# First cross attention of a fused two-layer kernel: context sent and scored by key halves, two gate matrices sent behind the natural context, two copies exchanged between engines

## The chip, the core and the metric

The kernel is one program on one core of a Trainium2 chip. The core has TensorE (matrix products from SBUF into PSUM), VectorE, ScalarE, GpSimd, and SyncE, which here only issues transfers (DMA). Each engine works through its own queue in order; they wait for each other by semaphores. The metric is the device time of one execution in microseconds (us). The time before is 114.51 us, the median of three runs from 114.26 to 114.81.

## The reference

The reference runs six residual blocks over `x` (4 batches x 32 rows x 128); two of them also read a context of 4 x 512 x 128. The change lies in the first, a pair of cross attentions with a gate, on y = layernorm(x):

```python
Q_char = linear(y, Wq_c, bq_c);  K_sub = linear(ctx, Wk_s, bk_s);  V_sub = linear(ctx, Wv_s, bv_s)
char2sub = softmax(Q_char @ K_sub.T * scale) @ V_sub          # 32 queries, 512 keys per batch
Q_sub = linear(ctx, Wq_s, bq_s); K_char = linear(y, Wk_c, bk_c); V_char = linear(y, Wv_c, bv_c)
sub2char = softmax(Q_sub @ K_char.T * scale) @ V_char         # 512 queries, 32 keys
sub2char = interp_linear(sub2char, 32)                        # back to 32 rows, mean of two near rows
gate = sigmoid(concat(char2sub, sub2char) @ Wg.T + bg)
x = x + gate * char2sub + (1 - gate) * sub2char
```

Behind it come a differential self attention, a mixture of experts, a second cross attention over the same context, a causal self attention and a second mixture of experts.

## The kernel before

Everything is float32, and the whole working set stays in SBUF. The 128 partitions of `x` are 4 batches x 32 rows. The order of work is written out by hand, one block of code per engine, and every wait is an explicit semaphore; no scheduler or pool moves anything. `mm` (L885) records nearly every matrix product, so in the profile most of TensorE's rows have that one line, and tiles tell them apart. A float32 product runs as two passes: a row "x2" is one product. `fill` are products of zeros between real ones.

SyncE (L289 to L307) issues the transfers in one queue: `x0`, `head` (identity, two matrices, and 75 columns of biases), `pair`, two halves of the transposed context `ctxT`, `w0` (six matrices of this block), the natural context `ctxN`, the constants `con`, and then the weights of later blocks.

The scores are `qpT` (the queries folded with both projections) against `ctxT`. A batch's 32 queries are 32 output partitions, that is one of four column groups of the array; the four batches fill bank 0 of PSUM, 512 keys wide. The halves of `ctxT` are two batches each, so products of batches 0 and 1 wait for the first transfer, those of 2 and 3 for the second. VectorE then takes the negative maximum over all 512 keys (L402), combines it with the bias term `qbk` (L405), and ScalarE takes the exponential in two halves with their sums (L780). TensorE transposes them (L994), VectorE copies them to `p0T` (L413, L415), TensorE multiplies with `ctxN` into bank 0 (16 products, `pc_mm`). GpSimd adds the two sums (L338); VectorE takes the reciprocal (L417) and scales the result to `pcN` (L427). TensorE transposes `pcN` (L1011), ScalarE copies it to `pcT` (L789).

The second attention needs only two context rows for each row of `x`, those beside the middle of its 16 (`near`, `LO`); it gives `s2`, `e2`, `pa`, `paT` and, spread over the batches, `paBD` (L431). `vcg` holds the values of that attention and their gate part, made from y and four matrices: two transposed value matrices out of `w0` and two that TensorE and ScalarE make (`hg`). GpSimd makes a negated value matrix, `W_NEG`, out of `w0` (L336).

The mix is six products: for the gate (bank 1), for the difference E (bank 2) and for the sum B (bank 7) one with `paBD` and one with `pcT` each. ScalarE takes the tanh of the gate (L791), VectorE makes `td` (L437) from it and E, and the block's result, `x` number 1 (L440), from `td` and B. Behind the six products TensorE has pieces of the second cross attention's keys (`bg`) and then the transpose of the next normalised input.

Of the kernel before, what the change touches and what calls it, by code (L numbers as in the profile page):

```python
# [1358 lines left out]
```

## Time and profile before

| | us |
|---|---|
| median of three runs | 114.51 (114.26 to 114.81) |
| profiled execution | 114.09 |
| its span | 111.9 |
| TensorE products busy in the span | 101.9 (91%) |
| VectorE busy | 65.0 (58%) |
| ScalarE busy | 49.6 (44%) |
| GpSimd busy | 11.2 (10%) |
| transfers in all | 14.2 MB |

The span is what the profiler saw of one execution, from the first to the last instruction; the execution's own time has 2.2 us around it. The clock that TensorE was granted is full speed, 1.00, throughout. TensorE's busy share includes its zero products and overlaps of passes, so it is no measure of how well it is used.

### The profile page before, as it was taken

The page shows a single profiled execution, that of the slowest core. Times are in us where ns is not written, and L with a number is a line of the kernel's source. Part 1 is how long each engine was busy: PE and PEld are TensorE (multiplying, and loading weights), DVE is VectorE, ACT ScalarE, POOL GpSimd, SP SyncE. Part 2 cuts the span into 40 slices and gives each one's busy share as a digit, 9 for nine tenths or more (in the row PEclk, how much of TensorE's full clock was granted, in tenths as well). Part 3 has the DMA queues.
Part 4 walks back from the last instruction along what each step waited for, and adds up shares of the span by engine and source line. Part 5 has one row for each costly group of instructions (what it writes and reads, how often), then busy time and mean ns, then how long its engine had stood idle before and what let it go on. Part 6 is the DMA issues. An engine that isn't in the chain of part 4 may idle for free.

```text
span 111.9 us, 2599 instructions
## 1 busy us (share of the span) xinstructions
PE 101.9 (91%) x989; PEld 85.7 (77%) x989; DVE 65.0 (58%) x206; ACT 49.6 (44%) x131; POOL 11.2 (10%) x37
## 2 busy tenths in 40 slices
PE   6999899979999999999989768989969979999991
PEld 6885697857789999999976435747956858899990
DVE  0314644876632966655556867889854684275552
ACT  5011424488263444444850969578600471042220
POOL 2401007002210100000013011010001000100000
DMA  2899999999999600000000000000000000000000
GB/s 54 245 369 415 348 359 417 416 422 426 455 430 385 266 10 3 0 0 6 0 0 0 0 0 0 6 3 0 6 0 0 0 6 0 0 0 0 0 6 23
DMA packets 3339, 14.20 MB, mean 127 GB/s; under 512 B 504, under 2 KB 1152, under 8 KB 2432
## 3 DMA queue, kind: packets, MB, share of 16 engines
q1 hardware_dynamic: 3328, 14.04, 32.1%
q8 instruction: 8, 0.13, 0.4%
q14 instruction: 3, 0.02, 0.1%
HBM read 13.98 MB, written 0.07 MB: 125 GB/s over the span
## 4 chain that ended last, share of the span: by engine, by line
PE 79%; DVE 14%; ACT 2%; issue 2%; POOL 1%; DVEq 0%; POOLq 0%
PE PS L885 71%; PE PS L1178 5%; DVE nmx L628 5%; PE PS L890 1%; PE PS L1065 1%; DVE ex L467 1%; DVE um L486 1%; ACT xe L838 1%; DVE mx L465 1%; DVE m L402 1%; DVE ctxT L638 1%; DVE ctxN L638 1%; ACT vb L762 1%; ACT e L780 1%; POOL rs L328 0%
## 5 line engine op out<-in xcount | busy, mean ns | idle before, releaser
L885 PE MATMUL PS<-yT,wab 128*128 128x128 f32 x128 | 15.8, 276 | 0.2 <-DVE yT L549 0.2
L885 PEld LDWEIGHTS PS<-yT,wab 128*128 128x128 f32 x128 | 14.9, 192 | 0.4 <-DVE yT L549 0.4
L831 ACT ACTIVATE sa<-PS,head 128x128 f32<-128x128 f32 x32 | 9.2, 367 | 12.2 <-PE PS L885 12.2
L838 ACT ACTIVATE xe<-PS,nmx 128x512 f32<-128x512 f32 x16 | 10.8, 686 | 6.5 <-DVE nmx L628 6.5
L572 DVE SCALAR_TENSOR_TENSOR hT<-PS,head,sa 128x128 f32<-128x128 f32 x32 | 9.1, 343 | 6.8 <-ACT sa L831 3.7
L885 PE MATMUL PS<-blank 128*128 128x128 f32 (+1 forms) x69 | 12.1, 313 | 1.0 <-POOL blank L315 1.0
L1178 PE MATMUL PS<-head,xe 128*128 128x128 f32 x64 | 10.0, 284 | 2.2 <-ACT xe L838 1.4
L1178 PEld LDWEIGHTS PS<-head,xe 128*128 128x128 f32 x64 | 6.8, 140 | 6.7 <-ACT xe L838 4.4
L628 DVE TENSOR_REDUCE nmx<-PS 128x1 f32<-128x512 f32 x16 | 9.9, 684 | 3.3 <-PE PS L885 3.3
L885 PEld LDWEIGHTS PS<-blank 128*128 128x128 f32 (+1 forms) x69 | 10.1, 211 | 2.2 <-POOL blank L315 1.0
L885 PE MATMUL PS<-yT,wgu 128*128 128x128 f32 x72 | 9.5, 278 | 0.2 <-DVE yT L712 0.2
L885 PEld LDWEIGHTS PS<-yT,wgu 128*128 128x128 f32 x72 | 8.7, 192 | 0.4 <-DVE yT L712 0.4
L879 ACT ACTIVATE sa<-PS 128x256 f32<-128x256 f32 x9 | 3.5, 384 | 12.1 <-PE PS L885 12.1
L328 POOL TENSOR_TENSOR rs<-mv,half 128x1 f32<-128x1 f32 x7 | 3.9, 554 | 48.3 <-DVE mv L382 44.8
L885 PE MATMUL PS<-wdn,hT 128*128 128x128 f32 x64 | 8.4, 277 | 0.0
L885 PEld LDWEIGHTS PS<-wdn,hT 128*128 128x128 f32 x64 | 7.7, 192 | 0.1
L885 PE MATMUL PS<-wdo,hT 128*128 128x128 f32 x36 | 5.4, 278 | 0.0
L767 ACT ACTIVATE kb<-PS 128x256 f32<-128x256 f32 (+1 forms) x5 | 1.9, 424 | 7.7 <-PE PS L885 7.6
L885 PEld LDWEIGHTS PS<-wdo,hT 128*128 128x128 f32 x36 | 4.7, 192 | 0.2 <-DVE hT L721 0.2
L756 ACT ACTIVATE kx<-PS,head 128x512 f32<-128x512 f32 x4 | 2.7, 687 | 4.5 <-PE PS L885 4.5
L885 PE MATMUL PS<-kx,wab 32*128 32x512 f32 x32 | 4.6, 639 | 0.1
L734 DVE SCALAR_TENSOR_TENSOR acc<-PS,oh,acc 128x128 f32<-128x128 f32 x7 | 2.4, 349 | 3.4 <-PE PS L885 3.3
(213 smaller groups left out, 172.4 us busy)
## 6 DMA issues: line engine op xcount, KB each, us to landing
wab<-in_wab SPq DMA_DIRECT2D x4, 1024.0 KB, 15.7
wgu<-in_wgu SPq DMA_DIRECT2D x1, 2304.0 KB, 25.2
wdn<-in_wdn SPq DMA_DIRECT2D x4, 512.0 KB, 16.5
wdo<-in_wdo SPq DMA_DIRECT2D x1, 1152.0 KB, 27.5
ctxT<-in_early SPq DMA_DIRECT2D x2, 512.0 KB, 5.6
ctxN<-in_ctxN SPq DMA_DIRECT2D x1, 1024.0 KB, 8.5
w<-in_w SPq DMA_DIRECT2D x1, 512.0 KB, 8.8
w<-in_w SPq DMA_DIRECT2D x1, 384.0 KB, 6.5
```

The source lines that it names most:

```text
L328: g.tensor_tensor(rs[:, k:k + 1], mv[:, n, 1:2], half[:], ALU.pow).then_inc(s["rstd"], 1)
L572: v.scalar_tensor_tensor(hT[:, e % 2, f], PS[:, ab_banks(e, f)[1], f * P:(f + 1) * P], cv(C_B1B + n), sa[:, n % 4], ALU.add, ALU.mult).the ...
L628: v.tensor_reduce(nmx[:, n:n + 1], PS[:, n % NJ, :], AX, ALU.max, negate=True).then_inc(s["nmx"], 1)
L638: v.tensor_copy(xeT[n % (2 * NJ)][:, w], PS[:, x_bank(n) if n < B * NJ - 1 else 0, w]).then_inc(s["xeT_v"], 1)
L734: last = v.scalar_tensor_tensor(acc1[:, n % 2] if n < E1N else xs[6][:], src, oh[:, 3, n - 1:n], acc1[:, (n - 1) % 2], ALU.mult, ALU.add)
L756: a.activation(kx[:, u], src, ACT.Identity, bias=cv(C_BK1)).then_inc(s["bg_out"], 1)
L767: return a.activation(kb[:, n, :, batches], src[:, :, batches], ACT.Copy)
L831: a.activation(sa[:, n % 4], PS[:, ab_banks(e, f)[0], f * P:(f + 1) * P], ACT.Silu, bias=cv(C_B1A + n)).then_inc(s["sa"], 1)
L838: a.activation(xe[:, n % 3], PS[:, n % NJ, :], ACT.Exp, bias=nmx[:, n:n + 1], accum_out=smx[:, n:n + 1]).then_inc(s["xe"], 1)
L879: a.activation(sa1[:, n % 3], PS[:, n % 4, 0:256].rearrange("p (f t) -> p f t", f=FC1), ACT.Silu).then_inc(s["sa1"], 1)
L885: return t.matmul(o, lhsT, rhs, start=start, stop=stop, skip_group_check=True)
L1178: last = t.transpose(PS[:, bank, c * P:(c + 1) * P], xe[:, n % 3, c * P:(c + 1) * P], ident)
```

## The change

The context is laid out by key halves: the first transfer of `ctxT` now brings keys 0 to 255 of all four batches, the second keys 256 to 511 of all four. The scoring runs half by half, eight products of 256 columns instead of four of 512, the first four into bank 0, the last four into bank 6; each half's maximum is taken by itself, and the two are joined with the bias by three small operations instead of one. `key_tile` and `near` find the same columns in the new layout.

The 64 columns of the experts' biases move from `head` to `con`. `w0` goes in two transfers: four matrices where it was, the two transposed value matrices behind `ctxN`. The negation on GpSimd and the `vcg` product wait for the second one.

The scaling copy `pcN` moves from VectorE to ScalarE, ahead of ScalarE's copy `vcg`; the copy `pcT` moves from ScalarE to VectorE, behind `paBD`. At the mix, the E product with `paBD` goes ahead of the gate product with `pcT`.

```diff
@@ SyncE
             for h in range(2):
-                half_ctx = slice(h * 2 * NCTX, (h + 1) * 2 * NCTX)
+                half_ctx = slice(h * B * HALF, (h + 1) * B * HALF)
                 sp.dma_start(ctxT[:, half_ctx], A["early"][:, A_CTX + half_ctx.start:A_CTX + half_ctx.stop]).then_inc(s[f"ctxT{h}_in"], 16)
-            sp.dma_start(w0[:, W_VS:W_H], A["w0"]).then_inc(s["w0_in"], 16)
+            sp.dma_start(w0[:, W_VS:W_VST], A["w0"][:, W_VS:W_VST]).then_inc(s["w0_in"], 16)
             sp.dma_start(ctxN[:], A["ctxN"]).then_inc(s["ctxN_in"], 16)
+            sp.dma_start(w0[:, W_VST:W_H], A["w0"][:, W_VST:W_H]).then_inc(s["w0t_in"], 16)
             sp.dma_start(con[:], A["con"]).then_inc(s["con_in"], 16)
@@ GpSimd
-            g.wait_ge(s["w0_in"], 16)
+            g.wait_ge(s["w0t_in"], 16)
             g.tensor_scalar(w0[:, W_NEG], w0[:, W_VST], -1.0, None, ALU.mult).then_inc(s["wneg"], 1)
             g.wait_ge(s["e0"], 2)
             g.tensor_tensor(m0[:, 4:5], m0[:, 2:3], m0[:, 3:4], ALU.add).then_inc(s["sum0"], 1)
@@ VectorE
-            v.wait_ge(s["s0_mm"], 1)
-            v.tensor_reduce(m0[:, 0:1], PS[:, 0, :], AX, ALU.max, negate=True).then_inc(s["v_step"], 1)
+            for h in range(2):
+                v.wait_ge(s["s0_mm"], h + 1)
+                v.tensor_reduce(m0[:, 6 * h:6 * h + 1], PS[:, 6 * h, 0:HALF], AX, ALU.max, negate=True).then_inc(s["v_step"], 1)
+                v.wait_ge(s["v_step"], step())
+                if h == 0:
+                    v.wait_ge(s["qbk"], 1)
+                    v.tensor_tensor(m0[:, 7:8], m0[:, 0:1], qbk[:], ALU.subtract).then_inc(s["v_step"], 1)
+                    step()
+            v.wait_ge(s["v_step"], steps[0])
+            v.scalar_tensor_tensor(m0[:, 0:1], m0[:, 6:7], qbk[:, 0:1], m0[:, 7:8], ALU.subtract, ALU.min).then_inc(s["v_step"], 1)
             v.wait_ge(s["v_step"], step())
-            v.wait_ge(s["qbk"], 1)
-            v.scalar_tensor_tensor(m0[:, 1:2], m0[:, 0:1], qbk[:, 0:1], qbk[:], ALU.subtract, ALU.add).then_inc(s["m0b"], 1)
+            v.tensor_tensor(m0[:, 1:2], m0[:, 0:1], qbk[:], ALU.add).then_inc(s["m0b"], 1)
...
-            v.wait_ge(s["r0"], 1)
-            v.wait_ge(s["pc_mm"], 1)
-            v.tensor_scalar(pcN[:], PS[:, 0, 0:P], m0[:, 5:6], None, ALU.mult).then_inc(s["pcN"], 1)
             v.transpose(paT[:], pa[:]).then_inc(s["v_step"], 1)
...
+            v.wait_ge(s["pc_turned"], 1)
+            v.tensor_copy(pcT[:], PS[:, 4, 0:P]).then_inc(s["pcT"], 1)
@@ ScalarE
             for h in range(2):
-                part = slice(h * NCTX // 2, (h + 1) * NCTX // 2)
-                a.activation(e0[:, part], PS[:, 0, part], ACT.Exp, bias=m0[:, 1:2], accum_out=m0[:, 2 + h:3 + h]).then_inc(s["e0"], 1)
+                part = slice(h * HALF, (h + 1) * HALF)
+                a.activation(e0[:, part], PS[:, 6 * h, 0:HALF], ACT.Exp, bias=m0[:, 1:2], accum_out=m0[:, 2 + h:3 + h]).then_inc(s["e0"], 1)
...
+            a.wait_ge(s["r0"], 1)
+            a.wait_ge(s["pc_mm"], 1)
+            a.activation(pcN[:], PS[:, 0, 0:P], ACT.Copy, scale=m0[:, 5:6]).then_inc(s["pcN"], 1)
             a.wait_ge(s["vcg_mm"], 1)
             a.activation(vcg[:], PS[:, 3, 0:2 * P].rearrange("p (w d) -> p w d", w=2), ACT.Copy).then_inc(s["vcg"], 1)
-            a.wait_ge(s["pc_turned"], 1)
-            a.activation(pcT[:], PS[:, 4, 0:P], ACT.Copy).then_inc(s["pcT"], 1)
@@ TensorE
-            for b in range(B):
-                if b % 2 == 0:
-                    t.wait_ge(s[f"ctxT{b // 2}_in"], 16)
-                last = mm(PS[b * L:(b + 1) * L, 0, :], qpT[:, b * L:(b + 1) * L], ctxT[:, b * NCTX:(b + 1) * NCTX])
-            last.then_inc(s["s0_mm"], 1)
+            for h in range(2):
+                t.wait_ge(s[f"ctxT{h}_in"], 16)
+                for b in range(B):
+                    last = mm(PS[b * L:(b + 1) * L, 6 * h, 0:HALF], qpT[:, b * L:(b + 1) * L],
+                              ctxT[:, (h * B + b) * HALF:(h * B + b + 1) * HALF])
+                last.then_inc(s["s0_mm"], 1)
...
             t.wait_ge(s["hg"], 1)
+            t.wait_ge(s["w0t_in"], 16)
             mm(PS[:, 3, 0:2 * P].rearrange("p (w d) -> p w d", w=2), yT[:], w0[:, W_VCT:W_H + 1]).then_inc(s["vcg_mm"], 1)
...
             gate(paBD[:], vcg[:, 1])
+            mix(E_BANK, paBD[:], vcg[:, 0])
             t.wait_ge(s["pcT"], 1)
             gate(pcT[:], w0[:, W_G]).then_inc(s["g_mm"], 1)
-            mix(E_BANK, paBD[:], vcg[:, 0])
```

How this stands in VectorE's queue, from the scores' maximum to the block's result. `m` is `m0` or `m2` (peaks and sums), `p` is `p2`, `s` is `s2`. Before:

```order
7 L402 TENSOR_REDUCE m<-PS 128x1
8 L405 SCALAR_TENSOR_TENSOR m<-m,qbk 128x1
...
13 L417 RECIPROCAL m<-m 128x1
14 L419 RECIPROCAL m<-m 128x2
15 L421 TENSOR_SCALAR p<-e,m 128x32
16 L423 SCALAR_TENSOR_TENSOR pa<-e,m,p 128x32
17 L427 TENSOR_SCALAR pcN<-PS,m 128x128
18 L428 STREAM_TRANSPOSE paT<-pa 128x32
19 L431 SCALAR_TENSOR_TENSOR paBD<-paT,con 128x128
20 L433 COPY vb<-con 128x4x4
21 L437 SCALAR_TENSOR_TENSOR td<-PS,th 128x128
```

The same stretch of VectorE's queue after:

```order
7 L404 TENSOR_REDUCE m<-PS 128x1
8 L408 TENSOR_TENSOR m<-m,qbk 128x1
9 L404 TENSOR_REDUCE m<-PS 128x1
10 L411 SCALAR_TENSOR_TENSOR m<-m,qbk 128x1
11 L413 TENSOR_TENSOR m<-m,qbk 128x1
...
16 L425 RECIPROCAL m<-m 128x1
17 L427 RECIPROCAL m<-m 128x2
18 L429 TENSOR_SCALAR p<-e,m 128x32
19 L431 SCALAR_TENSOR_TENSOR pa<-e,m,p 128x32
20 L433 STREAM_TRANSPOSE paT<-pa 128x32
21 L436 SCALAR_TENSOR_TENSOR paBD<-paT,con 128x128
22 L438 COPY vb<-con 128x4x4
23 L441 COPY pcT<-PS 128x128
```

One reduction became two with a small operation between them, one small operation became two behind them; `pcN` is gone from between `pa` and `paT`, and `pcT` stands behind `paBD`.

TensorE's queue at the mix, from the products with the natural context on. Before:

```order
24 L885 MATMUL PS<-ctxN,p0T 32x128 x16
25 L885 MATMUL PS<-w,yT 128x256
26 L1011 MATMUL PS<-head,pcN 128x128
27 L885 MATMUL PS<-w,head 128x128
28 L885 MATMUL PS<-vcg,paBD 128x128
29 L885 MATMUL PS<-w,pcT 128x128
30 L885 MATMUL PS<-vcg,paBD 128x128
31 L885 MATMUL PS<-w,pcT 128x128
32 L885 MATMUL PS<-vcg,paBD 128x128
33 L885 MATMUL PS<-w,pcT 128x128
```

And after, in the same queue:

```order
24 L893 MATMUL PS<-ctxN,p0T 32x128 x16
25 L893 MATMUL PS<-w,yT 128x256
26 L1026 MATMUL PS<-head,pcN 128x128
27 L893 MATMUL PS<-w,head 128x128
28 L893 MATMUL PS<-vcg,paBD 128x128 x2
29 L893 MATMUL PS<-w,pcT 128x128 x2
30 L893 MATMUL PS<-vcg,paBD 128x128
31 L893 MATMUL PS<-w,pcT 128x128
```

Both products with `paBD` for gate and E now stand ahead of the first with `pcT`; nothing else moved there.

## Rows read from the trace of the kernel before

**Rows 1.** The page's first line: the span of the profiled execution.

```profile
span 111.9 us, 2599 instructions
```

**Rows 2.** Chain of waits, 4 to 20 us: start us, length us, what.

```profile
11.81 0.44 DVE p0T L413
...
14.66 4.01 PE PS L885 x31
```

**Rows 3.** Timeline of TensorE's passes and weight loads (PEld), short stretches: start, length, instructions.

```profile
7.89 0.62 PE L885 MATMUL PS<-ctxT,qpT 128*32 128x512 f32 x2
...
8.34 0.92 PE L885 MATMUL PS<-ctxT,qpT 128*32 128x512 f32 x4
...
7.89 1.80 PE L885 MATMUL PS<-ctxT,qpT 128*32 128x512 f32 x8
...
8.63 0.14 PEld L885 LDWEIGHTS PS<-ctxT,qpT 128*32 128x32 f32 x4 [0.60 <-DMA ctxT<-in_early]
...
12.38 1.08 PE L885 MATMUL PS<-ctxN,p0T 128*32 128x128 f32 x32 [0.16 <-DVE p0T L413]
```

**Rows 4.** Timeline of VectorE (DVE), 9 to 22 us.

```profile
9.73 0.69 DVE L402 TENSOR_REDUCE m<-PS 128x1 f32<-128x512 f32 x1 [2.13 <-PE PS L885]
10.46 0.22 DVE L405 SCALAR_TENSOR_TENSOR m<-m,qbk 128x1 f32<-128x1 f32 x1
...
12.60 0.15 DVE L417 RECIPROCAL m<-m 128x1 f32<-128x1 f32 x1
...
13.13 0.25 DVE L423 SCALAR_TENSOR_TENSOR pa<-e,m,p 128x32 f32<-128x32 f32 x1
...
13.62 0.35 DVE L427 TENSOR_SCALAR pcN<-PS,m 128x128 f32<-128x128 f32 x1 [0.24 <-PE PS L885]
13.89 0.20 DVE L428 STREAM_TRANSPOSE paT<-pa 128x32 f32<-128x32 f32 x1
...
14.12 0.29 DVE L431 SCALAR_TENSOR_TENSOR paBD<-paT,con 128x128 f32<-128x128 f32 x1
...
16.34 0.29 DVE L440 SCALAR_TENSOR_TENSOR x<-PS,td 128x128 f32<-128x128 f32 x1 [0.15 <-PE PS L885]
...
21.45 0.42 DVE L465 TENSOR_REDUCE mx<-PS 128x8 f32<-128x256 f32 x1 [0.30 <-PE PS L885]
```

**Rows 5.** Timeline of ScalarE (ACT), 9 to 15 us.

```profile
10.71 0.47 ACT L780 ACTIVATE e<-PS,m 128x256 f32<-128x256 f32 x1 [3.56 <-DVE m L405]
...
14.13 0.38 ACT L787 ACTIVATE vcg<-PS 128x256 f32<-128x256 f32 x1 [1.70 <-PE PS L885]
...
14.41 0.27 ACT L789 ACTIVATE pcT<-PS 128x128 f32<-128x128 f32 x1
```

**Rows 6.** Timeline of GpSimd (POOL), 9 to 13 us.

```profile
9.61 0.54 POOL L336 TENSOR_SCALAR w<-w 128x128 f32<-128x128 f32 x1 [5.05 <-DMA w<-in_w]
11.82 0.19 POOL L338 TENSOR_TENSOR m<-m 128x1 f32<-128x1 f32 x1 [1.67 <-ACT e L780]
```

**Rows 7.** Timeline of SyncE's issues: start of the issue, its length.

```profile
3.04 0.43 SPq L295 DMA_DIRECT2D w<-in_w  x1
3.51 0.43 SPq L296 DMA_DIRECT2D ctxN<-in_ctxN  x1
3.99 0.67 SPq L297 DMA_DIRECT2D con<-in_con  x1
```

**Rows 8.** The page's transfers: count, KB each, us from issue to landing.

```profile
ctxN<-in_ctxN SPq DMA_DIRECT2D x1, 1024.0 KB, 8.5
...
w<-in_w SPq DMA_DIRECT2D x1, 384.0 KB, 6.5
...
pair<-in_early SPq DMA_DIRECT2D x1, 128.5 KB, 2.5
con<-in_con SPq DMA_DIRECT2D x1, 90.0 KB, 8.3
```

**Rows 9.** Busy time by stretch; last come TensorE's clock, transfer share, GB/s.

```profile
9.60:12.00 2.40, 2.24 (x38) 1.91 (x36) 1.48 (x5) 1.28 (x8) 0.72 (x2) 1.00 0.98 399
```

More of the change, by code:

```diff
@@ L29 @@
 KC = NCTX // P
+HALF = NCTX // 2
 H, DH = 16, 8
@@ L37 @@
 R = NCTX // L
-LO = R // 2 - 1
 EPS = 1e-5
@@ L45 @@
 (C_BKS, C_BQC, C_BVS, C_BQS, C_BKC, C_BVC, C_BG, C_LNW, C_BQ1, C_BK1, C_BV1) = range(11)
-C_B1A = 11
-C_B1B = C_B1A + E0N * FC0
-N_COLS = C_B1B + E0N * FC0
+N_COLS = 11
 R_GAMMA, R_BETA, R_BO, R_BPROJ, R_BG, R_LAMB = 0, D, 2 * D, 3 * D, 4 * D, 4 * D + E0N
@@ L58 @@
 K_MH = K_ALIBI + NJ * L
-N_CONST = K_MH + HL
+K_B1A = K_MH + HL
+K_B1B = K_B1A + E0N * FC0
+N_CONST = K_B1B + E0N * FC0
 MASKED = -1e30
@@ L163, in build @@
         qbk = sb("qbk", [P, 1])
-        m0 = sb("m0", [P, 6])
+        m0 = sb("m0", [P, 8])
         e0 = sb("e0", [P, NCTX])
@@ L572, in gate0 @@
                 v.scalar_tensor_tensor(hT[:, e % 2, f], PS[:, ab_banks(e, f)[1], f * P:(f + 1) * P],
-                                       cv(C_B1B + n), sa[:, n % 4], ALU.add, ALU.mult).then_inc(s["hT"], 1)
+                                       con[:, K_B1B + n:K_B1B + n + 1], sa[:, n % 4], ALU.add, ALU.mult).then_inc(s["hT"], 1)
             def add0(e):
@@ L830, in _ @@
                         a.wait_ge(s["hT"], n - 3)
-                    a.activation(sa[:, n % 4], PS[:, ab_banks(e, f)[0], f * P:(f + 1) * P], ACT.Silu, bias=cv(C_B1A + n)).then_inc(s["sa"], 1)
+                    a.activation(sa[:, n % 4], PS[:, ab_banks(e, f)[0], f * P:(f + 1) * P], ACT.Silu, bias=con[:, K_B1A + n:K_B1A + n + 1]).then_inc(s["sa"], 1)
             def ex_tile(n):
@@ L917, in _, with key_tile @@
             piece = [0]
+            def key_tile(b, c):
+                first = (c // 2 * B + b) * HALF + c % 2 * P
+                return ctxT[:, first:first + P]
             def bg(n):
@@ L926, in bg @@
                         t.wait_ge(s["bg_out"], 2)
-                    part = ctxT[:, (u % B) * NCTX + c * P:(u % B) * NCTX + (c + 1) * P]
+                    part = key_tile(u % B, c)
                     o = PS[:, bg_bank(u), c * P:(c + 1) * P]
@@ L982, in _ @@
             t.wait_ge(s["kqT"], 1)
-            near = ctxT[:].rearrange("c (b i r) -> c r b i", b=B, r=R)
+            near = ctxT[:].rearrange("c (h b i r) -> c h b i r", h=2, b=B, i=L)
             for r in range(2):
                 for b in range(B):
-                    last = mm(PS[b * L:(b + 1) * L, 5, r * L:(r + 1) * L], near[:, LO + r, b], kqT[:, b * L:(b + 1) * L], start=False)
+                    last = mm(PS[b * L:(b + 1) * L, 5, r * L:(r + 1) * L], near[:, r, b, :, (1 - r) * (R // 2 - 1)], kqT[:, b * L:(b + 1) * L], start=False)
             last.then_inc(s["s2_mm"], 1)
@@ L1308 @@
     I = {k: np.asarray(a) for k, a in inputs.items()}
-    ctx = I["ctx_1024"].reshape(B * NCTX, D)
+    ctx = I["ctx_1024"].reshape(B, L, 2, R // 2, D)
     def stack(*ws):
@@ L1322 @@
     cols += [I["L0_ffn_ln_w"], I[x1 + "bq"], I[x1 + "bk"], I[x1 + "bv"]]
-    cols += list(I["L0_ffn_b1a"].reshape(-1, P)) + list(I["L0_ffn_b1b"].reshape(-1, P))
+    con = shape_constants()
+    con[:, K_B1A:] = np.concatenate([I["L0_ffn_b1a"].reshape(-1, P), I["L0_ffn_b1b"].reshape(-1, P)]).T
     up = np.concatenate([I["L1_ffn_w_up_s"][None], I["L1_ffn_up"]])
@@ L1330 @@
     early[:, A_PAIR:A_PAIR + 2 * P + 1] = np.concatenate([I[x0 + "Wk_c"], I[x0 + "Wq_s"], I[x0 + "bq_s"][:, None]], 1)
-    early[:, A_CTX:] = ctx.T
+    early[:, A_CTX:] = ctx.transpose(4, 2, 0, 1, 3).reshape(P, B * NCTX)
     arrays = {
         "early": early,
-        "con": shape_constants(),
+        "con": con,
         "row": np.concatenate([I["L0_attn_ln_gamma"], I["L0_attn_ln_beta"], I[x1 + "bo"], I["L1_attn_b_proj"],
@@ L1343 @@
         "b2": I["L0_ffn_b2"],
-        "ctxN": ctx.reshape(B * KC, P, D).transpose(1, 0, 2),
+        "ctxN": ctx.transpose(0, 2, 1, 3, 4).reshape(B * KC, P, D).transpose(1, 0, 2),
         "wab": np.stack([I["L0_ffn_W1a"], I["L0_ffn_W1b"]]).transpose(2, 1, 0, 3),
```

## The prediction

> **What bounds the kernel now.** I read the page first for its span [rows 1], then the chain of waits between 5 and 20 us [rows 2], then the instructions of each engine there in order of time [rows 3 to 6], and last when each transfer is issued and lands [rows 7, 8]. The profiled execution took 114.09 us, of which the span is 111.9 [rows 1]; the median of the three timed runs is 114.51, 0.42 above it. The change touches only what lies before 16.6 us, so the question is how far the first attention's result, `x` of L440, moves from 16.34 [rows 4]. From there on all work is released by TensorE, VectorE and ScalarE themselves: the chain has TensorE unbroken from 14.66 for 4.01 us [rows 2], and no later instruction that I found waits for a transfer. A shift of `x` should therefore reach the end one for one.
>
> The chain before it: TensorE to 9.71, the maximum on VectorE (9.73), its combination with `qbk` (10.46), exp on ScalarE (10.71), transposes, the `p0T` copy (11.81), the products with ctxN (12.38), and the six gate and mix products from 14.66 [rows 2 to 5]. Scoring itself waits for the context: two batches start at 7.89, their second passes at 8.3, and the other two batches only at 8.63, when the second transfer is there [rows 3]. A pass of 512 columns thus holds its column group for 8.34 - 7.89 = 0.45 us. A row of a waiting weight load names that transfer [rows 3].
>
> **Scoring by key halves.** Before, the last transfer releases two batches of 512 keys: 2 passes x 0.45 plus about 0.17 until the results can be read is 1.06, 8.63 to 9.69. After, it releases four batches of 256 keys: 2 passes x 0.225 if the four run side by side, plus 0.17, and 0.05 for four more weight loads, 0.67 in all. That four column groups do run side by side, the ctxN products show: 32 passes of 128 columns, which would be 32 x 0.11 = 3.6 us in a row, take 1.08 [rows 3]. The first half, whose transfer is there before 7.89, ends before 8.6. The first load (`head`) is 64 columns, 32 KB, smaller; at some 400 GB/s [rows 9] the second context transfer lands 0.08 us earlier. So the scores are all there at 8.63 - 0.08 + 0.67 = 9.22 instead of 9.73.
>
> **Maximum.** The first half is reduced beside the second half's scoring, as is its subtraction of `qbk`. On the path: a reduction over 256 instead of 512 columns, 0.42 for 0.69 (nearest row: L465, also 256 columns from PSUM), then the L411 operation like L405 with 0.25 to the next start, and one more operation of a column, which costs 0.16 to 0.25; I take the 0.25 of L405 [rows 4]. ScalarE's exp starts at 9.22 + 0.46 + 0.25 + 0.25 = 10.18 for 10.71. Gain so far 0.53. The exp halves read two banks instead of one; the row of either half is the same form, so I charge nothing. With this the `p0T` copy is at 11.28 and the ctxN products could start at 11.85 for 12.38.
>
> **ctxN.** It lands at 3.51 + 8.5 = 12.01 [rows 7, 8]. 160 KB less go ahead of it (32 of `head`, 128 of the two gate matrices); it now moves 1024 KB between the landing of w0 (3.04 + 6.5 = 9.54) and 12.01, 415 GB/s, so it lands 0.39 us earlier, at 11.62, and is seen by TensorE some 0.06 later (w0: 9.54 to 9.61). That is 0.17 before the products need it: covered, but if the gain in transfer time is under 0.2, this wait takes the place of the old one. Products end, as seen by the next engine, at 13.62 - 0.53 = 13.09.
>
> **The two gate matrices.** They are a transfer of 128 KB behind ctxN: at the same rate 0.31, landing 11.93; by `con`, which lands (3.99 + 8.3 = 12.29) 0.28 after ctxN with 90 KB [rows 7, 8], 0.40 and 12.02. I take 11.93. The product that needs them runs at 12.86, no wait. But GpSimd's negation (0.54, 9.61 before) now waits for them, and in its queue behind it stands the sum of the exponentials (0.19 at 11.82), whose reciprocal VectorE takes at 12.60 [rows 4, 6]. Now: 11.93 + 0.07 + 0.54 + 0.19 + 0.03 = 12.76. VectorE waits there with the second reciprocal, `p2`, `pa`, `paT` and `paBD` queued behind. Its earlier work would let it go at 12.07, so the wait costs that engine 0.69. Con, w2 and everything behind are issued one issue (about 0.45 us) later, but the same bytes go ahead of them, and the transfers lag the issues by 8 us [rows 8], so I charge nothing; `con` still lands near 12.3 and `paBD` reads it at 13.8.
>
> **Copies exchanged.** `pcN` leaves VectorE (0.35) for ScalarE. A plain 128x128 copy there is 0.27; a 256-column exp with a column operand takes 0.47 where a plain copy of 256 takes 0.38, so 0.09 more for the scale column: 0.36 [rows 4, 5]. It is over at 13.45, before ScalarE's `vcg` copy (14.13 - 0.53 = 13.60), so it delays nothing. On VectorE `paT` no longer waits behind `pcN`: `pa` ends at 13.38 and `paT` could follow at 13.41 instead of 13.89, 0.48 earlier [rows 4]. The `pcT` copy, about 0.29 on VectorE, comes behind `paBD` and a small copy, ends near 14.45 and is needed by TensorE at 14.6: covered, by the two products now placed ahead of it.
>
> **Sum at the mix.** Two conditions release the first gate product. `vcg`: 14.51 - 0.53 = 13.98. `paBD`: before 14.12 + 0.29 = 14.41 [rows 4]; now 14.41 - 0.48 + (12.76 - 12.60) = 14.09, which is the later one. From `paBD` to the product I take 0.07 to 0.11 us; before, the product started 0.15 after `vcg`'s end. It starts at 14.20 for 14.66. The six products are the same number and, as `pcT` is there in time, unbroken. The tanh comes one product earlier relative to the last one, so `x` still waits for the last product. **`x` moves by 0.45 to 0.46 us**, and the median from 114.51 to 114.06. (Against its own time the profiled execution would become 113.64.)
>
> **A rule against this change.** Con's row has a transfer of 90 KB landing 0.28 us after the one ahead of it, though alone the 128.5 KB of `pair`, at the start, took 2.5 us from issue to landing [rows 8]: the latency is hidden behind what is in flight. The Trainium skill, DMA: Bandwidth & Descriptors (Anatomy of one DMA), fits a fixed cost of about 2 us to each DMA on GpSimd's path, most of it the receipt of the last write, and its Bandwidth section advises transfers of 1 MiB or more. If that cost came behind ctxN instead of beside it, the second gate piece would be the slower rival below.
>
> **Rivals.**
> A. *GpSimd is not what waits last.* If the second piece lands by 11.8 (a better rate, or `head`'s 32 KB worth more early on, where the transfers are slower), `vcg` releases the first product: `x` moves by 0.55 to 0.65. 114.51 - 0.60 = 113.91. For: only 0.11 between the two conditions. Against: needs two small errors on one side.
> B. *The transfer order yields less.* If 160 KB fewer bytes ahead bring ctxN only 0.10 instead of 0.39, it is seen at 11.97 and its wait takes the place of the old one, 0.12 late; the gate piece lands 0.29 later, at 12.22, and through GpSimd the first gate product comes 0.29 later: `x` moves by 0.16, and the median is 114.35. Against: ctxN ran at the full rate, so less ahead of it means earlier.
> C. *Slower: the split gate piece.* Place: GpSimd's negation with the sum queued behind it. Were its landing 2.5 us after ctxN's (`pair`'s latency [rows 8]), 11.62 + 2.5 = 14.12, that is 2.19 later than in my sum, and `x` would move 2.19 - 0.45 = 1.74 the other way: 116.25. It decides from a landing at 12.38 on (no gain), and over 12.96 the kernel is measurably slower. Against: con's 0.28.
> D. *The four column groups don't run side by side as wide passes.* If only pairs do, the second half needs 0.45 more again; of the 0.53 at the exp 0.08 is left, and `vcg` holds the mix to it: 114.43. Against: the ctxN rows.
>
> **How the numbers follow.** The likeliest case, 0.35 to 0.55 of gain, 0.50; A 0.22; B 0.14; C 0.03; D 0.05; 0.06 for effects further on that I can't place, of either sign. About 0.5% (0.57 us) is what a measurement of this kernel can tell from no change: the three runs spread over 0.55. With that spread on a centre of 114.06, a third of the likeliest case counts as faster, most of A, little else: 0.36. Slower: C, half of the unplaced, a stray of B: 0.06. Same: 0.58. The likeliest time is 114.06. The range takes in A with the head's gain and the runs' spread below (113.6), and B and D with it above (114.6).
>
> **What would show it.** Right: the scoring passes in two groups, the later released by the context transfer near 8.55, over near 9.2; exp near 10.2; GpSimd's negation near 12.0 and VectorE's reciprocal waiting for GpSimd at 12.76; the first gate product at 14.2, its weight load waiting for `paBD`; `x` at 15.9. Wrong: the ctxN products waiting for their transfer past 11.9 (B), the reciprocal not waiting (A), the negation after 12.4 (C), the second scoring group over 0.9 us long (D), or TensorE waiting for `pcT` between the mix products.

## The result and the profile after

The changed kernel took **113.91 us** (median of its runs, 113.45 to 114.31) against 114.52 for the kernel before on the same chip: a ratio of 0.9956, 0.9940 to 0.9973, which is 0.50 us less (0.31 to 0.69). The ratio leaves out the executions in a slower state; the medians of all executions lie 0.61 apart. Forecast was 114.06. In a second comparison (the first experiment below) the ratio was 0.9944, 0.9915 to 0.9972.

The two profiled executions, 113.91 after and 114.09 before, do not show that difference in their spans. The page of the changed kernel:

```profile
span 112.0 us, 2621 instructions
```

It is 0.1 longer than [rows 1]. The timeline of the changed kernel, 4 to 17 us, all engines, says why (start, length, engine, line; in brackets the idle time before and what ended it):

```profile
3.99 0.66 SPq L297 DMA_DIRECT2D w<-in_w  x1
...
4.69 1.67 SPq L298 DMA_DIRECT2D con<-in_con  x1
...
5.30 0.79 PE L893 MATMUL PS<-yT,mqk 128*128 128x128 f32 x2
...
6.60 0.39 PE L893 MATMUL PS<-head 128*128 128x128 f32 x2
...
8.47 1.20 PE L893 MATMUL PS<-ctxT,qpT 128*32 128x256 f32 x16
...
9.03 0.16 PEld L893 LDWEIGHTS PS<-ctxT,qpT 128*32 128x32 f32 x8 [0.40 <-DMA ctxT<-in_early]
...
9.74 0.42 DVE L404 TENSOR_REDUCE m<-PS 128x1 f32<-128x256 f32 x1
...
10.27 0.22 DVE L411 SCALAR_TENSOR_TENSOR m<-m,qbk 128x1 f32<-128x1 f32 x1
...
10.52 0.16 DVE L413 TENSOR_TENSOR m<-m,qbk 128x1 f32<-128x1 f32 x1
...
10.71 0.47 ACT L787 ACTIVATE e<-PS,m 128x256 f32<-128x256 f32 x1 [2.97 <-DVE m L413]
...
12.38 1.08 PE L893 MATMUL PS<-ctxN,p0T 128*32 128x128 f32 x32 [0.15 <-DVE p0T L421]
12.57 0.54 POOL L337 TENSOR_SCALAR w<-w 128x128 f32<-128x128 f32 x1 [7.95 <-DMA w<-in_w]
...
13.07 0.19 POOL L339 TENSOR_TENSOR m<-m 128x1 f32<-128x1 f32 x1
13.30 0.17 DVE L425 RECIPROCAL m<-m 128x1 f32<-128x1 f32 x1 [0.61 <-POOL m L339]
...
13.58 0.37 ACT L795 ACTIVATE pcN<-PS,m 128x128 f32<-128x128 f32 x1 [1.16 <-PE PS L893]
...
14.12 0.38 ACT L797 ACTIVATE vcg<-PS 128x256 f32<-128x256 f32 x1 [0.18 <-PE PS L893]
...
14.37 0.29 DVE L436 SCALAR_TENSOR_TENSOR paBD<-paT,con 128x128 f32<-128x128 f32 x1
...
14.66 0.28 DVE L441 COPY pcT<-PS 128x128 f32<-128x128 f32 x1
...
14.72 0.71 PE L893 MATMUL PS<-vcg,paBD 128*128 128x128 f32 x4 [0.17 <-DVE paBD L436]
...
16.43 0.29 DVE L447 SCALAR_TENSOR_TENSOR x<-PS,td 128x128 f32<-128x128 f32 x1
```

The weight load at 9.03 is the one that waits for the second context transfer; before it stood at 8.63 [rows 3]. This execution got its context 0.40 later. Call that moment R. From R to `x`, the first attention's result, it is 16.43 - 9.03 = 7.40, and before 16.34 - 8.63 = 7.71 [rows 3, 4]. So the path that the change works on became 0.31 shorter, and the late transfer hid it in this trace. (One thing said ahead of the diff is wrong: the transfers do not hold keys 0 to 255 and 256 to 511. A row of `x` has 16 keys; the first transfer brings the first 8 of each row's 16, the second the last 8, and `ctxN` is laid out alike. That is 256 keys of every batch in each, so the scoring's counts stand.)

The chain of waits of the changed kernel, 4 to 20 us (start, length, what), no longer runs through `p0T` [rows 2]:

```profile
3.99 8.50 DMA w<-in_w
12.48 0.08 issue
12.57 0.54 POOL w L337
13.10 0.17 POOL m L339
...
13.30 0.17 DVE m L425
...
14.37 0.30 DVE paBD L436
...
14.72 4.04 PE PS L893 x31
```

It runs through the second gate piece, GpSimd's negation and sum, and VectorE to `paBD`. The page's transfers of the changed kernel (KB, us from issue to landing):

```profile
ctxN<-in_ctxN SPq DMA_DIRECT2D x1, 1024.0 KB, 8.6
...
w<-in_w SPq DMA_DIRECT2D x1, 256.0 KB, 6.6
...
w<-in_w SPq DMA_DIRECT2D x1, 128.0 KB, 8.5
con<-in_con SPq DMA_DIRECT2D x1, 122.0 KB, 8.1
```

The first gate piece lands at 3.04 + 6.6 = 9.64, ctxN at 3.51 + 8.6 = 12.11, the second gate piece at 3.99 + 8.5 = 12.49.

### The profile page after: what moved, and what is told of

Its sections match the earlier page's. It is cut to its first block, busy times and chain, and to the rows that moved or that the text cites. A ratio compares the mean times of both kernels' runs of the same rounds, so it can differ in the third digit from the quotient of the medians.

```text
span 112.0 us, 2621 instructions
## 1 busy us (share of the span) xinstructions
PE 101.8 (91%) x997; PEld 86.2 (77%) x997; DVE 65.4 (58%) x209; ACT 49.9 (45%) x131; POOL 11.2 (10%) x37
## 4 chain that ended last, share of the span: by engine, by line
PE 69%; DVE 13%; DMA 8%; SPq 3%; issue 2%; ACT 2%; POOL 1%; DVEq 0%
PE PS L893 61%; DMA w<-in_w 8%; PE PS L1193 5%; DVE nmx L635 5%; PE PS L898 1%; PE PS L1080 1%; SPq L294 1%; DVE ex L474 1%; DVE um L493 1%; ACT xe L846 1%; DVE mx L472 1%; DVE ctxT L645 1%; DVE ctxN L645 1%; ACT vb L769 1%; POOL rs L329 1%
## 5 line engine op out<-in xcount | busy, mean ns | idle before, releaser
L839 ACT ACTIVATE sa<-PS,con 128x128 f32<-128x128 f32 x32 | 9.3, 366 | 12.1 <-PE PS L893 12.1
L579 DVE SCALAR_TENSOR_TENSOR hT<-PS,con,sa 128x128 f32<-128x128 f32 x32 | 9.1, 344 | 6.8 <-ACT sa L839 3.7
```

The lines of the kernel that those rows point to most:

```text
L839: a.activation(sa[:, n % 4], PS[:, ab_banks(e, f)[0], f * P:(f + 1) * P], ACT.Silu, bias=con[:, K_B1A + n:K_B1A + n + 1]).then_inc(s["sa"], 1)
```

## The experiments

Since the landing differs from execution to execution, all traces are compared by the path from R to `x`. The table holds every trace; the ratio is against the kernel before timed on the same chip (median 114.38 to 114.58 in the five groups of runs).

| kernel | R | x starts | R to x | span | own time less span | ratio (95%) |
|---|---|---|---|---|---|---|
| before | 8.63 | 16.34 | 7.71 | 111.9 | 2.19 | |
| before_again | 9.63 | 17.34 | 7.71 | 112.9 | 2.42 | 1.0025 (0.9984 to 1.0065) |
| halves_alone | 9.19 | 16.62 | 7.43 | 112.2 | 2.38 | 0.9976 (0.9939 to 1.0014) |
| changed | 9.03 | 16.43 | 7.40 | 112.0 | 1.91 | 0.9956 (0.9940 to 0.9973) |
| changed_again | 9.52 | 16.94 | 7.42 | 112.5 | 2.05 | 0.9944 (0.9915 to 0.9972) |
| neg_twice | 9.03 | 17.07 | 8.04 | 112.6 | 1.92 | 1.0013 (0.9978 to 1.0048) |
| sum_first | 9.09 | 16.39 | 7.30 | 111.9 | 2.01 | 0.9903 (0.9868 to 0.9937) |
| sum_first_again | 9.64 | 16.96 | 7.32 | 112.5 | 2.11 | 0.9955 (0.9922 to 0.9989) |
| by_batch | 9.30 | 17.00 | 7.70 | 112.6 | 2.01 | 1.0002 (0.9954 to 1.0049) |
| copies_back | 8.52 | 16.22 | 7.70 | 111.8 | 1.94 | 0.9992 (0.9959 to 1.0026) |
| w0_whole | 9.05 | 16.49 | 7.44 | 112.1 | 2.07 | 0.9970 (0.9938 to 1.0001) |
| vcg_early | 9.14 | 16.56 | 7.42 | 112.0 | 2.10 | 0.9970 (0.9941 to 1.0000) |
| prompt_mix | 8.63 | 15.80 | 7.17 | 111.3 | 1.79 | 0.9945 (0.9914 to 0.9976) |
| prompt_mix_again | 8.36 | 15.53 | 7.17 | 111.0 | 1.81 | 0.9979 (0.9950 to 1.0008) |

Two things hold in all of it. A kernel profiled twice has the same path within 0.02, though R differs by up to 1.0. And span less `x` is 95.4 to 95.6 everywhere: a shift of `x` reaches the end one for one.

**The changed kernel again** (no edit). Theory G: GpSimd's sum, held behind the negation, is what the reciprocal waits for. Its rival: `vcg` is the later condition, and that wait costs nothing.

> The changed kernel once more, as the measure for the runs beside it and as a second execution to read. Theory G (GpSimd's sum waits last): VectorE's reciprocal waits for GpSimd again, ratio to the kernel before 0.995 to 0.997. Theory T (only the transfers' landing in that one execution was late, the reciprocal waits in some executions only): the reciprocal follows the p0T copy without a wait. Where TensorE's passes become short (6.1 us in the first execution, 5.2 in that of the kernel before) may differ again; if it is earlier, the scoring starts at 7.9 instead of 8.5.

Ratio 0.9944, path 7.42, and the reciprocal again waits for GpSimd, 0.64 us. The gain and the chain are those of the kernel, not of one execution.

**One negation more**, to price that wait: the identical operation a second time, ahead of the sum.

```diff
             g.tensor_scalar(w0[:, W_NEG], w0[:, W_VST], -1.0, None, ALU.mult).then_inc(s["wneg"], 1)
+            g.wait_ge(s["wneg"], 1)
+            g.tensor_scalar(w0[:, W_NEG], w0[:, W_VST], -1.0, None, ALU.mult).then_inc(s["wneg"], 1)
@@ TensorE
-            t.wait_ge(s["wneg"], 1)
+            t.wait_ge(s["wneg"], 2)
```

> GpSimd's negation is done twice, the second time over the first, ahead of the sum. Theory G: every added nanosecond of GpSimd reaches the end, 0.55 to 0.6 us slower than the changed kernel, x number 1 that much later, ratio near 1.000. Theory T (vcg or the transfers release the mix, GpSimd has time left): at most 0.2 us slower.

The timeline of neg_twice:

```profile
13.71 0.20 POOL L341 TENSOR_TENSOR m<-m 128x1 f32<-128x1 f32 x1
13.94 0.16 DVE L427 RECIPROCAL m<-m 128x1 f32<-128x1 f32 x1 [1.25 <-POOL m L341]
...
15.36 0.71 PE L895 MATMUL PS<-vcg,paBD 128*128 128x128 f32 x4 [0.24 <-DVE paBD L438]
```

With R at 9.03 as in the changed kernel's trace, the sum starts 0.64 later, the mix 0.64 later and `x` 0.64 later (0.55 to 0.6 was expected). Time added on GpSimd there goes to the end in full: G is shown. How much can be gained there is the next experiment.

**The sum ahead of the negation.**

```diff
-            g.wait_ge(s["w0t_in"], 16)
-            g.tensor_scalar(w0[:, W_NEG], w0[:, W_VST], -1.0, None, ALU.mult).then_inc(s["wneg"], 1)
             g.wait_ge(s["e0"], 2)
             g.tensor_tensor(m0[:, 4:5], m0[:, 2:3], m0[:, 3:4], ALU.add).then_inc(s["sum0"], 1)
+            g.wait_ge(s["w0t_in"], 16)
+            g.tensor_scalar(w0[:, W_NEG], w0[:, W_VST], -1.0, None, ALU.mult).then_inc(s["wneg"], 1)
```

> The sum of the exponentials stands ahead of the negation in GpSimd's queue, so it no longer waits for the second gate transfer. Theory G: the reciprocal goes 0.6 to 0.7 us earlier and follows the p0T copy, paBD 0.6 earlier; but vcg then releases the mix, 0.1 to 0.15 before paBD did, so 0.1 to 0.2 us faster than the changed kernel. Theory T: no change. A third way: the negation is now late for the E product and the gain is lost.

The timeline of sum_first:

```profile
12.66 0.15 DVE L425 RECIPROCAL m<-m 128x1 f32<-128x1 f32 x1
...
13.80 0.29 DVE L436 SCALAR_TENSOR_TENSOR paBD<-paT,con 128x128 f32<-128x128 f32 x1
...
14.18 0.38 ACT L797 ACTIVATE vcg<-PS 128x256 f32<-128x256 f32 x1 [0.18 <-PE PS L893]
...
14.71 0.68 PE L893 MATMUL PS<-vcg,paBD 128*128 128x128 f32 x4
```

The reciprocal waits for nothing and `paBD` ends at 14.09, but the mix starts only at 14.71, after `vcg` ends (14.18 + 0.38 = 14.56). Of the 0.63 us by which `paBD` comes earlier, `vcg` lets 0.10 through, as expected: the path is 7.30. The ratio of 0.9903 would be 1.1 us less than before, where the path has 0.41. The same kernel once more, two groups of runs later:

> The version with GpSimd's sum ahead of its negation, once more, beside prompt_mix. Its trace had 7.30 us from the release of the second scoring group to x, 0.10 less than the changed kernel, while its ratio to the kernel before was 0.990, 0.4% less than the changed kernel's. If the trace is right the ratio is about 0.995 here; if the ratio is, something in it saves time outside the first 17 us, and span less x is under 95.5.

Path 7.32, ratio 0.9955: the same path, so the 0.9903 did not repeat and is taken for scatter between groups of runs. A single ratio here can be off by more than its interval.

**Only the key halves taken back**, all else as changed: the layout by batches, 512-column products, one reduction. TensorE's part of the edit:

```diff
-            for h in range(2):
-                t.wait_ge(s[f"ctxT{h}_in"], 16)
-                for b in range(B):
-                    last = mm(PS[b * L:(b + 1) * L, 6 * h, 0:HALF], qpT[:, b * L:(b + 1) * L],
-                              ctxT[:, (h * B + b) * HALF:(h * B + b + 1) * HALF])
-                last.then_inc(s["s0_mm"], 1)
+            for b in range(B):
+                if b % 2 == 0:
+                    t.wait_ge(s[f"ctxT{b // 2}_in"], 16)
+                last = mm(PS[b * L:(b + 1) * L, 0, :], qpT[:, b * L:(b + 1) * L], ctxT[:, b * NCTX:(b + 1) * NCTX])
+            last.then_inc(s["s0_mm"], 1)
```

> The changed kernel with the scoring as before: context transfers by batches, four products of 512 columns in one bank, one maximum; all else as changed. If the key halves are what gains (my sum gives 0.53 us at the exponential), this is 0.3 to 0.5 us slower than the changed kernel, limited by what GpSimd's chain already takes: 0.1 to 0.2 if theory G holds, since paBD does not wait for the scores. If the context transfer lands too late for the halves to matter, the same time as the changed kernel.

Ratio 1.0002 and path 7.70, that of the kernel before within 0.01. Under G only 0.1 to 0.2 was expected from this edit, since GpSimd's sum is late in either layout; it is 0.30. The timeline of by_batch shows the miss:

```profile
13.63 0.16 DVE L418 RECIPROCAL m<-m 128x1 f32<-128x1 f32 x1 [0.27 <-POOL m L339]
...
14.79 0.38 ACT L790 ACTIVATE vcg<-PS 128x256 f32<-128x256 f32 x1 [0.17 <-PE PS L886]
...
15.32 0.68 PE L886 MATMUL PS<-vcg,paBD 128*128 128x128 f32 x4
```

The reciprocal waits only 0.27, `paBD` ends at 14.99, and `vcg`, which follows the ctxN products, ends at 15.17 and releases the mix. Without the halves the scoring is the bound through `vcg`, and all 0.30 is gone.

**The kernel before again** (no edit), for the late R. Theory L: the landing of `ctxT` varies from execution to execution and shifts everything. Rival: the change itself makes it late.

> The kernel before once more, as a second execution to read beside those of the changed one. In its first trace the second context transfer landed at 8.6 us; in five traces with the change or most of it, at 9.0 to 9.5. Theory L (landing differs from execution to execution): here too it lands at 9.0 or later, scoring ends 1.06 after it, x number 1 comes at 16.8 to 17.3. Theory C (the change itself delays the landing, by the other row pitch of the packed array or the added transfer): it lands at 8.6 again, x at 16.3. Ratio 1.000 in either.

The timeline of before_again:

```profile
9.63 0.14 PEld L885 LDWEIGHTS PS<-ctxT,qpT 128*32 128x32 f32 x4 [1.01 <-DMA ctxT<-in_early]
...
17.34 0.29 DVE L440 SCALAR_TENSOR_TENSOR x<-PS,td 128x128 f32<-128x128 f32 x1 [0.15 <-PE PS L885]
```

The very same program has R 1.00 later than in the trace that the prediction was read from, `x` 1.00 later and a span 1.0 longer, over the same path of 7.71. L is shown, and the rival is not needed.

**The key halves alone**, put into the kernel before; `head`, `w0`, the copies and the mix stay as they were. Its edit is the halves' part of the change's diff, of which the core:

```diff
-                half_ctx = slice(h * 2 * NCTX, (h + 1) * 2 * NCTX)
+                half_ctx = slice(h * B * HALF, (h + 1) * B * HALF)
@@ ScalarE
-                a.activation(e0[:, part], PS[:, 0, part], ACT.Exp, bias=m0[:, 1:2], accum_out=m0[:, 2 + h:3 + h]).then_inc(s["e0"], 1)
+                a.activation(e0[:, part], PS[:, 6 * h, 0:HALF], ACT.Exp, bias=m0[:, 1:2], accum_out=m0[:, 2 + h:3 + h]).then_inc(s["e0"], 1)
```

> The kernel before with the key halves alone (two transfers by halves, eight products of 256 columns, two maxima and the joining operations); loads, copies and mix as before. If the halves are the whole gain: 0.4 us faster than before, as fast as the changed kernel or a little faster, since GpSimd's sum has nothing ahead of it here. If the ctxN transfer then holds the products, the gain is 0.1 to 0.3 and a weight load waits for ctxN after the p0T copy has ended.

The timeline of halves_alone:

```profile
12.66 1.08 PE L893 MATMUL PS<-ctxN,p0T 128*32 128x128 f32 x32 [0.27 <-DMA ctxN<-in_ctxN]
12.77 0.15 DVE L425 RECIPROCAL m<-m 128x1 f32<-128x1 f32 x1
```

The path is 7.43: **the halves alone shorten it by 0.28, the whole change by 0.30.** (The ratio, 0.9976, is too wide to tell the two apart.) The sum isn't late (no wait at 12.77), but ctxN is: its products wait 0.27 for the transfer.

**`w0` whole again**, with the halves, the small `head`, the exchanged copies and the new mix order kept (TensorE's wait for the second piece goes as well).

```diff
-            sp.dma_start(w0[:, W_VS:W_VST], A["w0"][:, W_VS:W_VST]).then_inc(s["w0_in"], 16)
+            sp.dma_start(w0[:, W_VS:W_H], A["w0"]).then_inc(s["w0_in"], 16)
             sp.dma_start(ctxN[:], A["ctxN"]).then_inc(s["ctxN_in"], 16)
-            sp.dma_start(w0[:, W_VST:W_H], A["w0"][:, W_VST:W_H]).then_inc(s["w0t_in"], 16)
@@ GpSimd
-            g.wait_ge(s["w0t_in"], 16)
+            g.wait_ge(s["w0_in"], 16)
```

> The changed kernel with w0 in one transfer of six matrices ahead of ctxN, as before; all else as changed. GpSimd's negation is then over long before the sum, so theory G gives the reciprocal straight behind the p0T copy. ctxN lands 0.3 later, 12.4 to 12.8 us: if the products wait for it, it takes 0.15 to 0.2 of the 0.4 us that the sum ahead of the negation gained. Net 0.1 to 0.3 us faster than the changed kernel; slower than it would show that the split is worth its price.

The timeline of w0_whole:

```profile
12.53 1.08 PE L892 MATMUL PS<-ctxN,p0T 128*32 128x128 f32 x32 [0.28 <-DMA ctxN<-in_ctxN]
12.63 0.15 DVE L424 RECIPROCAL m<-m 128x1 f32<-128x1 f32 x1
```

Expected was 0.1 to 0.3 faster than the changed kernel; the path is 7.44, 0.04 longer. The reciprocal is free, but ctxN comes at R + 3.48 where the changed kernel's products start at R + 3.35, and `vcg` follows them. What the split costs on GpSimd it gives back at ctxN, to 0.04.

**Only the copies and the mix order taken back** (`pcN` to VectorE between `pa` and `paT`, `pcT` to ScalarE behind `vcg`, the E product behind the gate's). VectorE's part of the edit:

```diff
             v.wait_ge(s["v_step"], step())
+            v.wait_ge(s["r0"], 1)
+            v.wait_ge(s["pc_mm"], 1)
+            v.tensor_scalar(pcN[:], PS[:, 0, 0:P], m0[:, 5:6], None, ALU.mult).then_inc(s["pcN"], 1)
             v.transpose(paT[:], pa[:]).then_inc(s["v_step"], 1)
@@
-            v.wait_ge(s["pc_turned"], 1)
-            v.tensor_copy(pcT[:], PS[:, 4, 0:P]).then_inc(s["pcT"], 1)
```

> The changed kernel with the two copies and the order at the mix as before: pcN on VectorE between pa and paT, pcT on ScalarE, gate product with pcT ahead of the E product. In the changed kernel's trace pa ends at 14.08 and the reciprocal waits for GpSimd; pcN (0.35) would then stand between pa and paT, and paBD comes 0.35 later: 0.35 us slower, 7.75 from the release of the second scoring group to x, as slow as the kernel before. If the exchange of copies carries nothing, the same time as the changed kernel.

The timeline of copies_back:

```profile
12.80 0.16 DVE L425 RECIPROCAL m<-m 128x1 f32<-128x1 f32 x1 [0.62 <-POOL m L339]
...
13.62 0.35 DVE L435 TENSOR_SCALAR pcN<-PS,m 128x128 f32<-128x128 f32 x1
...
14.13 0.29 DVE L439 SCALAR_TENSOR_TENSOR paBD<-paT,con 128x128 f32<-128x128 f32 x1
```

Path 7.70 for the 7.75 expected, ratio 0.9992. With the sum late, `pcN` stands in front of `paT` on VectorE, and the whole gain is gone: `paBD` starts at R + 5.61 for R + 5.34. So the exchange is what makes the split affordable. It isn't worth 0.30 by itself: in halves_alone the old copies stand beside a prompt sum, and the path is as short. Beside the halves there are thus four cases: neither split nor exchange 7.43, the exchange alone 7.44 (w0_whole), the split alone 7.70, both 7.40. The small `head` and the mix order were not tried alone.

**`vcg` before the ctxN products.** The changed kernel and sum_first show that `paBD` and `vcg` both hold the mix within 0.1 to 0.2. Here `w0` is whole, the product for `vcg` and its copy go ahead of the ctxN products (ScalarE's copy `hg` moves ahead for it), and all three products with `paBD` ahead of the three with `pcT`. The core of the edit:

```diff
@@ TensorE
+            t.wait_ge(s["hg"], 1)
+            mm(PS[:, 3, 0:2 * P].rearrange("p (w d) -> p w d", w=2), yT[:], w0[:, W_VCT:W_H + 1]).then_inc(s["vcg_mm"], 1)
             t.wait_ge(s["ctxN_in"], 16)
```

> A version meant to beat both: changed kernel, w0 whole ahead of ctxN, the vcg product in TensorE's gap ahead of the ctxN products (its ScalarE inputs hg and its copy vcg moved ahead accordingly), and all three products with paBD ahead of the three with pcT. In the changed kernel's trace vcg ends at 14.50, paBD would end at 14.1 with an early reciprocal, and pcT at 14.7 to 14.9; the last product then starts 0.6 after pcT instead of 1.2 after vcg. Expected 0.4 to 0.5 us faster than with the sum first, 0.8 than the changed kernel, less 0.2 if ctxN is late. If ctxN is what binds throughout, no faster than w0_whole.

The timeline of vcg_early:

```profile
12.18 0.70 PE L892 MATMUL PS<-w,yT 128*128 128x256 f32 x2
...
12.81 1.08 PE L892 MATMUL PS<-ctxN,p0T 128*32 128x128 f32 x32
...
13.78 0.29 DVE L435 SCALAR_TENSOR_TENSOR paBD<-paT,con 128x128 f32<-128x128 f32 x1
...
14.44 0.33 PE L1024 MATMUL PS<-head,pcN 128*128 128x128 f32 x1 [0.55 <-ACT pcN L796]
```

0.8 us was expected and nothing came: 7.42, no faster than w0_whole, as the expectation's other case had it. `vcg` is ready at 13.29 and `paBD` at 14.07, yet TensorE's queue has the transpose of `pcN` ahead of the mix, and `pcN` needs the ctxN products. Those start at R + 3.67, 0.32 later than in the changed kernel: 0.13 of it is the wait for ctxN that w0_whole has too, the rest comes behind the product that was moved. A third condition, right behind the other two, had been left out of the expectation.

**A prompt mix**: the same with the `hg` copy on VectorE, so that `vcg`'s product runs between the two transposes of the exponentials and is out of the way; the bias products of the gate move ahead of the transposes, and the three products with `paBD` come first as in vcg_early. The core of the edit:

```diff
@@ VectorE
+            v.wait_ge(s["hg_mm"], 1)
+            v.tensor_copy(w0[:, W_H:W_G + 1], PS[:, 3, 0:2 * P].rearrange("p (w d) -> p w d", w=2)).then_inc(s["hg"], 1)
@@ TensorE
                 if h == 0:
-                    gate(for_all(cv(C_BVS)), w0[:, W_GC])
+                    t.wait_ge(s["hg"], 1)
+                    mm(PS[:, 3, 0:2 * P].rearrange("p (w d) -> p w d", w=2), yT[:], w0[:, W_VCT:W_H + 1]).then_inc(s["vcg_mm"], 1)
```

> A second version meant to beat both, after vcg_early, whose vcg product stood in front of the ctxN products and held them 0.3 us. Here w0 is whole ahead of ctxN; VectorE instead of ScalarE makes the copy hg in its gap before p0T; the two gate products with biases stand right behind the hg products, and the vcg product between the two transposes of the exponential, so nothing is ahead of the ctxN products but their own data; at the mix, the transpose of pcN, three products with paBD, three with pcT. Counted from the release of the second scoring group, x number 1 came 7.71 us later in both traces of the kernel before and 7.40 to 7.42 in those of the changed one. If the late vcg is what the mix then waits for, here it is 6.9 to 7.0, 0.4 to 0.5 us faster than the changed kernel, 0.8 than before. If ctxN's landing 3.5 us after the second context transfer holds everything behind it, about 7.3.

> prompt_mix once more, since its one trace was also the one with the early context transfer. From the release of the second scoring group to x its trace had 7.17 us, 0.54 less than the kernel before and 0.24 less than the changed one, but not the 6.9 to 7.0 hoped for. If 7.17 is the kernel's own, it comes again whatever the landing, and the ratio to the kernel before is 0.9953 (0.54 of 114.4) give or take 0.003. If it only had luck, the trace has 7.3 to 7.4.

The timeline of prompt_mix:

```profile
11.27 0.70 PE L892 MATMUL PS<-w,yT 128*128 128x256 f32 x2
...
11.80 0.38 PE L1009 MATMUL PS<-head,e 128*128 128x128 f32 x2
...
12.14 0.38 PEld L892 LDWEIGHTS PS<-ctxN,p0T 128*32 128x32 f32 x16 [0.19 <-DMA ctxN<-in_ctxN]
...
12.22 0.42 DVE L424 COPY p0T<-PS 128x256 f32<-128x256 f32 x1 [0.35 <-PE PS L1009]
...
12.70 0.38 PEld L892 LDWEIGHTS PS<-ctxN,p0T 128*32 128x32 f32 x16 [0.19 <-DVE p0T L424]
```

Both traces have a path of 7.17, the shortest of all, 0.54 below the kernel before and 0.24 below the changed one (expected: 6.9 to 7.0). What is left are ctxN at R + 3.51 and the second `p0T` copy: at 12.22 it has waited 0.35 for the second transpose, which now stands behind the product for `vcg`. The medians, 113.86 and 113.84, are below 113.91 and 113.99 of the changed kernel by 0.1 only; by the execution's own time the two can't be told apart.

## Why the prediction was right, and where it missed

The size was right: 113.91 for 114.06, inside the range, and a change of under 0.5%, as it held likeliest. Part of that is luck. Of the 0.45 forecast, 0.37 lay on the path from R to `x`, which gave 0.30, and 0.08 in an earlier R, which could not be seen. What fills the gap to the measured 0.50 stood in no term of the sum (see what remains open). The numbers below count from R, so that the late transfer of the changed trace doesn't enter. "Forecast" is the prediction's own time less its R of 8.55.

| step | before | forecast | after |
|---|---|---|---|
| second half's (before: whole) reduction starts | 1.10 | 0.67 (scores done) | 0.71 |
| exp starts | 2.08 | 1.63 | 1.68 |
| ctxN products start | 3.75 | 3.30 | 3.35 |
| negation starts | 0.98 | 3.45 | 3.54 |
| reciprocal starts | 3.97 | 4.21 | 4.27 |
| `vcg` ends | 5.88 | 5.43 | 5.47 |
| `paBD` ends | 5.78 | 5.54 | 5.63 |
| first gate product | 6.03 | 5.65 | 5.69 |
| `x` | 7.71 | 7.34 | 7.40 |

*Scoring by halves*: held. The second group of eight passes of 256 columns takes 0.64, for which 0.67 was forecast; the four column groups run side by side, and rival D is out. (The 32 x 0.11 of the prediction is 3.5, not 3.6; nothing hangs on it.)

*Maximum*: held. The exp comes 0.97 after the second reduction starts; 0.96 was forecast and the old form took 0.98. The shorter reduction only pays for the operation more. All of the gain at the exp is scoring.

*ctxN covered*: held. The products wait for `p0T` (0.15), and ctxN moved at the forecast rate: 1024 KB from 9.64 to 12.11 is 415 GB/s, the landings being given to 0.1 us. Rival B, a transfer order that yields less, is out; w0_whole and halves_alone show the wait of 0.27 that the smaller `w0` avoids.

*The second gate piece* is **the step that was mis-sized.** The prediction has it land 3.38 after R, at 0.31 behind ctxN by the rate (it kept 0.40, by `con`, as the other end), and the negation start at 3.45. It landed at 12.49 - 9.03 = 3.46, and the negation starts at 3.54; in the six other traces with the split it starts at 3.54 to 3.60. In the changed kernel's trace the piece landed 12.49 - 12.11 = 0.38 behind ctxN, but over all seven traces with the split that reading runs from 0.27 to 0.39, so how much of the delay lies behind ctxN and how much before it isn't resolved. The 0.09 run through the negation and the sum into `paBD`, as neg_twice shows; 0.06 of them are left in the path. Every other step between was within 0.05.

*GpSimd's queue*: held. Negation to reciprocal 0.73 (0.76 forecast), VectorE's wait 0.61 to 0.64 (0.69). Rival A, GpSimd not last, gives the measured 113.91 to the hundredth, and is still not what happened: in every trace of the changed kernel the reciprocal waits for the sum.

*Rival C*, the split piece landing late by a latency of its own, is out: the piece landed 0.38 after the transfer ahead of it, not 2.5, though 8.5 after its issue. The Trainium skill (DMA: Bandwidth & Descriptors, Anatomy of one DMA) puts a fixed cost of about 2 us on each DMA of GpSimd's path; for these transfers of SyncE no such cost shows between one landing and the next.

*Copies exchanged*: held in their times (`pcN` on ScalarE 0.37 for 0.36; `pcT` ready at 14.94, the products with it from 15.26; from the first gate product to `x` 1.71 for 1.68 before). The 0.48 by which the prediction moves `paT` is counted against the kernel before, where `pcN` also waits 0.24 for its products [rows 4], so it is no price of the exchange. copies_back has that price: 0.27 at `paBD` and 0.30 at `x`, and only where the sum is late. What the parts are worth without each other the prediction did not ask; beside the halves, split and exchange together bring 0.02 or 0.03.

*`con`* was forecast near 12.3 and lands at 4.69 + 8.1 = 12.79, with 32 KB more and issued later; `paBD` reads it at 14.37, so this miss cost nothing.

*The landing 0.08 earlier by the smaller `head`* could not be seen. R is 9.03 on average in the eleven traces with the small `head` and 9.15 in the three with the old one, each spread over 1.0 or more.

**What remains open.** The path explains 0.30 of the measured 0.50 (0.31 to 0.69). The executions timed beside the experiments divide the rest, as each has its own time and its span. In the second comparison the mean span is 111.96 for 112.33 before, 0.37 less, which agrees with the path within its scatter; the mean time outside the span is 1.99 for 2.14, 0.15 less. The kernel before has that outside time at two levels, 50 of its 98 executions above 2.2 us (to 2.46) and the others from 1.79 on; of the 30 of the changed kernel none is above 2.18. What makes the upper level isn't known. It is not the size of `head`, by which the single traces of the table could be divided: copies_back and prompt_mix have the small `head`, and 9 and 5 of their 12 executions stand above 2.2.

## What to carry to other kernels

When a path starts at a transfer, measure it from the moment that transfer is seen, not from the start of the execution: here that gave 0.02 us of agreement between traces whose spans differ by 1.0, and told 0.1 us steps apart that the execution times could not. Splitting the arrival along the axis that gives every column group work on the last piece is what paid; the other parts of the change cost and gave back the same on the path, which only taking each back by itself could show. A join with three conditions 0.1 us apart pays only for what moves all three; list what stands in each queue ahead of it before pricing any one, and look at small operations in the queue behind a wait that is made later.
